# Blank rows spread over three batches and second expert weights in four pieces, in a fused gated attention and mixture-of-experts kernel

**Trace summary.** The page is one execution under the profiler, slowest core; times in us unless marked ns, Lnnn a source line. Parts: engine busy times, 40 slices in busy tenths (PEclk is TensorE's granted clock), DMA queues, the critical chain, the costliest instruction groups (busy, mean ns, idle before and its releaser), DMA issues.

```text
span 304.3 us, 7214 instructions
## 1 busy us (share of the span) xinstructions
PE 248.4 (82%) x2685; PEld 138.1 (45%) x2689; DVE 194.1 (64%) x509; ACT 159.4 (52%) x371; POOL 97.5 (32%) x224
## 2 busy tenths in 40 slices
PE   3166776768198897989999999998999878799994
PEld 1024412533034343455545565554544434389993
DVE  4696378754279996798989996788781216222221
ACT  2216644365224874575866867775679223064541
POOL 4101513472125461152454237204130312023443
PEclk9999989968779999799999999999999999999998
DMA  4559969521940014031020212411200100797100
GB/s 109 148 141 299 331 215 331 176 91 54 224 64 3 1 55 145 0 82 42 2 81 16 78 42 77 158 41 55 63 3 1 37 2 18 216 349 233 56 9 12
DMA packets 30031, 30.89 MB, mean 102 GB/s; under 512 B 5444, under 2 KB 25115, under 8 KB 29997
## 3 DMA queue, kind: packets, MB, share of 16 engines
q1 hardware_dynamic: 18029, 16.06, 19.2%
q10 hardware_dynamic: 11104, 12.78, 12.7%
q0 software_dynamic: 864, 1.59, 1.5%
HBM read 15.28 MB, written 15.42 MB: 101 GB/s over the span
## 4 chain that ended last, share of the span: by engine, by line
PE 37%; DVE 21%; DMA 11%; ACT 9%; POOL 7%; issue 7%; SPq 5%; ACTq 3%; POOLq 0%; DVEq 0%
PE psC L582 8%; PE psB L582 7%; DVE nmx L1500 6%; DMA qs<-q_parts 6%; PE psA L582 6%; DMA k_parts<-k1p 4%; PE psG L582 4%; PE psX L587 3%; PE psD L587 3%; ACT pT L1165 3%; PE psG L587 2%; POOL rstd L1711 2%; SPq L476 2%; ACTq L1203 1%; DVE stat L1273 1%
## 5 line engine op out<-in xcount | busy, mean ns | idle before, releaser
L1500 DVE TENSOR_REDUCE nmx<-psB 128x1 f32<-128x512 f32 x128 | 82.5, 678 | 20.1 <-PE psB L582 19.3
L1165 ACT ACTIVATE pT<-psA 128x512 f32<-128x512 f32 x128 | 70.8, 598 | 12.2 <-PE psA L582 11.0
L582 PE MATMUL psB<-ks,qs 112*128 112x512 bf16 x128 | 46.5, 395 | 12.4 <-DMA qs<-q_parts 10.0
L582 PE MATMUL psA<-qs,ks 115*128 115x256 bf16 x256 | 44.7, 276 | 1.2 <-ACT pT L1165 0.7
L582 PE MATMUL psC<-pT,v_live 128*32 128x256 f32 x512 | 30.9, 382 | 0.3 <-ACT ou L1175 0.3
L582 PEld LDWEIGHTS psA<-qs,ks 115*128 115x128 bf16 x256 | 21.1, 98 | 21.1 <-ACT pT L1165 8.3
L582 PEld LDWEIGHTS psB<-ks,qs 112*128 112x128 bf16 x128 | 11.3, 97 | 33.2 <-issue 13.0
L1916 POOL DMA_INDIRECT out_rows<-pT x15 | 14.8, 983 | 28.4 <-DVE pT L1608 28.1
L582 PEld LDWEIGHTS psC<-pT,v_live 128*32 128x32 f32 x512 | 15.5, 110 | 12.5 <-issue 3.6
L1212 ACT ACTIVATE pT<-psA,b_tiles 128x128 f32<-128x128 f32 x32 | 9.1, 368 | 18.4 <-PE psB L582 11.8
L582 PE MATMUL psG<-k1p,onesb 128*128 128x512 bf16 x68 | 17.3, 379 | 1.5 <-issue 1.5
(11 more groups left out here) (229 smaller groups left out, 467.2 us busy)
## 6 DMA issues: line engine op xcount, KB each, us to landing
row_dram<-ou ACTq DMA_DIRECT2D x13, 650.0 KB, 6.6
w1s<-in_L_ffn_W ACTq DMA_DIRECT2D x15, 256.0 KB
ks<-k_parts SPq DMA_DIRECT2D x16, 192.0 KB, 3.0
pT<-row_dram SPq DMA_DIRECT2D x15, 130.0 KB, 3.6
k_parts<-k1p SPq DMA_DIRECT2D x4, 384.0 KB, 3.0
qs<-q_parts SPq DMA_DIRECT2D x16, 96.0 KB, 3.2
k_parts<-k1p SPq DMA_DIRECT2D x4, 256.0 KB, 3.2
ctx_in<-in_ctx SPq DMA_DIRECT2D x4, 192.0 KB, 3.4
```

The lines of the kernel that those rows point to most:

```text
L582: return nc.tensor.matmul(o, l, r, start=start, stop=stop, **k)
L1165: nc.scalar.activation(pT[:, o:o + 512], psA[:, (i % 2) * 512:(i % 2) * 512 + 512], ACT.Exp).then_inc(*probs.step(b, f"e{g}_{i}"))
L1500: nc.vector.tensor_reduce(nmx[:, col:col + 1], psB[:, (i % 2) * 512:(i % 2) * 512 + 512], AX_X, ALU.max, negate=True).then_inc(*maxima.ste ...
```

**Old kernel.**

| what | value |
|---|---|
| time, median of 3 runs | 310.57 us (309.5 to 312.28) |
| profiled execution: its own time, its span | 306.58 us, 304.3 us |
| busy: PE, DVE, ACT, POOL | 82%, 64%, 52%, 32% of the span |
| moved by DMA | 30.89 MB, mean 102 GB/s |
| chain that ended last, by engine | PE 37%, DVE 21%, DMA 11%, ACT 9% |

**Task.**

```python
x = x + tanh(g_xattn[0]) * L0_xattn(layernorm(x), ctx)      # one head of 128
x = x + tanh(g_ffn[0])   * L0_ffn(layernorm(x))             # FP4 quantize/dequantize, gate/up/down
x = x + tanh(g_xattn[1]) * L1_xattn(layernorm(x), ctx)      # 16 heads of 8, then relu(o@W1+b1)@W2+b2
x = x + tanh(g_ffn[1])   * L1_ffn(layernorm(x))             # 8 experts, top 1

def L1_ffn(x):                                              # W1 (8,128,512), W2 (8,512,128)
    probs = softmax(x @ Wr); idx = argmax(probs)
    outs  = [gelu(x @ W1[e] + b1[e]) @ W2[e] + b2[e] for e in range(8)]
    return max(probs) * outs[idx]
```

**Patch.**

- The blank row gets a buffer of its own (blank), so the write of ou no longer waits for the 13 blank DMAs. They are issued at other steps of ScalarE's order, over batches 0 to 2 in place of 0 and 1.
- w2e is loaded in four DMAs of two experts each from ScalarE's queue, at steps of batches 2 and 3, in place of one from SyncE's queue in batch 0.
- Inside a row the token number and the gate come before the residual (x3), which starts at column D + 4.

```diff
+TOKEN, GATE, X3 = D, D + 1, D + 4
 BLANKS = 13
-BLANK_AT = [(0, "s0"), (0, "pT0"), (0, "s1"), (0, "pT1"), (0, "xqT"), (0, "gate0"), (0, "gate1"), (0, "hqT0"),
-            (0, "hqT1"), (0, "cT"), (1, "aT"), (1, "q0"), (1, "s0")]
+BLANK_AT = [(0, "hqT0"), (0, "cT"), (0, "q1"), (1, "s0"), (1, "gate0"), (1, "hqT0"), (1, "cT"), (1, "q1"), (2, "aT"),
+            (2, "s0"), (2, "gate0"), (2, "gate1"), (2, "hqT0")]
+W2_AT = [(2, "cT"), (2, "q1"), (3, "s0"), (3, "gate0")]
...
+        blank = sb("blank", [P, PAY])
...
-        blank = ou[:, 0:PAY]
-        TOKEN = 2 * D + 1
...
-            sp.dma_start(w2e[:, :].rearrange("p (e c d) -> p (e c) d", e=E, d=D),
-                         a["L1_ffn_W2"].rearrange("e (c p) d -> p (e c) d", p=P)).then_inc(ew_loaded, 16)
...
-            pe.wait_ge(ew_loaded, 16)
+            pe.wait_ge(ew_loaded, 16 * len(W2_AT))
...
-                    if g == 0 and b == 0:
-                        act.wait_ge(rows_blank, 16 * BLANKS)
...
+            def w2_first(n, b_at, name):
+                then = s[name]
+
+                def f(b):
+                    if b == b_at:
+                        e = E // len(W2_AT)
+                        act.dma_start(w2e[:, n * e * F:(n + 1) * e * F].rearrange("p (e c d) -> p (e c) d", e=e, d=D),
+                                      a["L1_ffn_W2"][n * e:(n + 1) * e].rearrange("e (c p) d -> p (e c) d", p=P)
+                                      ).then_inc(ew_loaded, 16)
+                    then(b)
+
+                s[name] = f
+
+            for n, (b_at, name) in enumerate(W2_AT):
+                w2_first(n, b_at, name)
             walk(s)
...
-                done(nc.vector.scalar_tensor_tensor(pv[:, :, D:2 * D], r3(psX[:, 0:LQ], NT), tg[:, 1:2],
+                done(nc.vector.scalar_tensor_tensor(pv[:, :, X3:X3 + D], r3(psX[:, 0:LQ], NT), tg[:, 1:2],
                                                     r3(x2b[:, :], NT), ALU.mult, ALU.add), b, "x3")
```

More of the change, by code:

```diff
@@ L1035, in _ @@
             def _(b):
-                act_ln(act, b, "d", 3, lambda t: pay[:, t * PAY + D:t * PAY + 2 * D],
+                act_ln(act, b, "d", 3, lambda t: pay[:, t * PAY + X3:t * PAY + X3 + D],
                        lambda t: pay[:, t * PAY:t * PAY + D], tact, tpool)
@@ L1248, in f @@
                         rows = row_dram[n * BLOCK:(n + 1) * BLOCK, :].rearrange("(n p) c -> p n c", p=P)
-                        act.dma_start(rows, blank.rearrange("p (o c) -> p o c", o=1).broadcast_to([P, BLOCK // P, PAY])
+                        act.dma_start(rows, blank[:, :].rearrange("p (o c) -> p o c", o=1).broadcast_to([P, BLOCK // P, PAY])
                                       ).then_inc(rows_blank, 16)
@@ L1531, in _ @@
             def _(b):
-                dve_stat(dve, b, tdve, "d", lambda t: pay[:, t * PAY + D:t * PAY + 2 * D], 3)
+                dve_stat(dve, b, tdve, "d", lambda t: pay[:, t * PAY + X3:t * PAY + X3 + D], 3)
             @step("logit")
@@ L1579, in _ @@
                 done(nc.vector.reciprocal(pmax[:, :], lsum[:, :]), b, "pmax")
-                nc.vector.tensor_scalar(pv[:, :, 2 * D:2 * D + 1], pmax[:, :].rearrange("p (t o) -> p t o", o=1),
+                nc.vector.tensor_scalar(pv[:, :, GATE:GATE + 1], pmax[:, :].rearrange("p (t o) -> p t o", o=1),
                                         tg[:, 3:4], None, ALU.mult).then_inc(*tdve.step(b, "gate"))
@@ L1607, in dve_tile @@
             dve.wait_ge(e_down, k + 1)
-            nc.vector.scalar_tensor_tensor(slot(eo, k, D), down_bank(k), slot(xg, k, PAY)[:, 2 * D:2 * D + 1],
-                                           slot(xg, k, PAY)[:, D:2 * D], ALU.mult, ALU.add).then_inc(e_out, 1)
+            nc.vector.scalar_tensor_tensor(slot(eo, k, D), down_bank(k), slot(xg, k, PAY)[:, GATE:GATE + 1],
+                                           slot(xg, k, PAY)[:, X3:X3 + D], ALU.mult, ALU.add).then_inc(e_out, 1)
         @block.vector
@@ L1898, in _ @@
                                  allow_small_or_imprecise_dtypes=True))
-            const(nc.gpsimd.memset(blank, 0.0))
+            const(nc.gpsimd.memset(blank[:, :], 0.0))
             nc.gpsimd.iota(blank[:, TOKEN:TOKEN + 1].bitcast(I32), [[0, 1]], base=T, channel_multiplier=0
```

**After the run.** Run time went up by 1.3%.

| | before | after |
|---|---|---|
| time, median of 19 runs each | 309.5 us | 312.79 us |
| ratio after / before, 95% interval | | 1.0132 (1.010 to 1.0165) |
| profiled execution: span | 304.3 us | 312.7 us |

The change makes the kernel slower, by 1.3% in the ratio and by 1.1% in the medians. The two profiled executions differ by 8.4 us, more than the medians do.

A forecast was written before the change was run, and what follows sets the result against it. Batches 0 to 2 were taken as bound by a chain from engine to engine through key and query loads and stores; -2.8 + 1.0 = -1.8 us gave 308.8 us, range 304 to 313.

The forecast's parts named there:

- Later blanks and w2e pieces fall between loads and I give them nothing.: Blanks after the five near 65 to 71 us, and the w2e pieces: forecast to fall between loads, 0 us.
- The gain of 2.8 us: Early key store, no longer behind 2 MB of w2e: 5.79 us against a median of 3.0, stage ends 2.8 us sooner.
- One us for the blanks from 66 to 74 us: Five blanks close together before the stores and loads ending at 83.43 us: 1 us taken as delay of the loads.
- The 331 GB/s taken for the fullest slice: Rate used for the five blanks, 3.25 MB: an estimated 9.8 us, from 65 to 75 us or so.
- Equal issue work: Issue work about equal: 13 blanks either way, four w2e pieces on ScalarE in place of one on SyncE.
- The moved payload columns cost nothing: New order of columns inside a row: forecast to cost nothing.
- The way to the other side: Five blanks stretch stores and loads at 72 to 83 us by 4 us: 313.8 us; slower by over 1% given 0.20.
- the part given 2 us: Within the way to the other side: later blanks stretch the loads of the next batch by 2 us.

**Why the prediction was wrong: a gain too large, and the late DMAs priced at nothing.**

The prediction was 308.8 us, a gain of 1.8 us; the kernel became slower instead (312.79 us against 309.5, ratio 1.0132). The time lies just inside the range given, 304 to 313 us, but on the other side of the kernel before. The main cause is where a few of the late DMAs leave. Moving five of the 17 (three blanks and two w2e pieces), from just ahead of stores, loads and small moves that the chain waits for to 18 to 30 us, took the ratio from 1.0132 to 0.9927 (0.9883 to 0.9971), with bytes, issues and queue unchanged; by the plain medians from 1.011 to 0.998.

- **"Later blanks and w2e pieces fall between loads and I give them nothing."** This step failed. In the two traces the change lost 4.8 us between the key parts and the query parts of batch 2. A blank left at 118.40 us, just ahead of a 6 KB move of row maxima for batch 0 and of the loads of batch 1. TensorE stood idle 1.97 us for the move and then 1.24 us for the loads, against 1.76 us in all before. From those key parts to the first scores of batch 1 it took 9.25 us, 9.1 to 9.6 in all four profiles with that blank, 7.2 to 7.7 in all four without. Two w2e pieces at 154.75 and 156.34 us held up another such move: it took 3.65 us, and 3.76 and 3.99 us in the two other profiles in which those two pieces leave there, and TensorE stood idle 1.0 to 1.4 us for it; in the five others no such wait is on the chain between 140 and 160 us. With the blanks alone back in batches 0 and 1 the ratio was 1.0054, with w2e alone back 1.007, with both back 0.9986 (own blank buffer and new row layout kept). Against the kernel with both back, late pieces alone cost 0.7% (1.0054 - 0.9986, or 2.1 us of 309.5) and late blanks alone 0.8% (1.007 - 0.9986, or 2.6 us); the sum, 4.7 us, is about the 4.5 us of both together (1.0132 - 0.9986). Each ratio is uncertain by about 0.4%, so these shares are rough. The trace ahead of the change had the places: every batch has its own stores, loads and moves on the chain, and each late issue should have been laid beside them.

- **The gain of 2.8 us** from a key store without 2 MB ahead of it was mis-sized. It was the store's time above the median, but the copy behind the store had been idle only 1.73 us for it. That copy started 8.03 us after the key parts before and 6.71 us after; from there on it waited for a TensorE product, so 1.3 us came free in these two traces and not 2.8. Of these, 0.8 us were left when the query parts of batch 0 were made (39.00 against 38.21 us). The next wait behind the one removed was the bound. Nor is the gain sure: in all six other profiles the copy waited for TensorE too, and it started 8.1 to 8.2 us after the key parts in four of them and 6.71 us in two, one of which has the 2 MB back ahead of the store.

- **One us for the blanks from 66 to 74 us** was no worse than that at the loads. From the query parts of batch 0 to its first scores it took 12.32 us before and 12.81 us after (74.16 to 86.97), and 13.50 us in the kernel with both parts undone. The load on the chain did not stretch: 3.91 us against 4.30. (The 331 GB/s taken for the fullest slice is not the fullest, which has 349; that changes little.)

- **Equal issue work** held in number and not in effect: one of the three blanks that leave close together took 1.90 us to issue on ScalarE, and the chain waited 0.85 us for the copy behind it (1.43 us in the profile with w2e back and the blanks late). **The moved payload columns cost nothing**, as forecast: the kernel that keeps the layout and the buffer, with both schedules undone, has ratio 0.9986 (0.9943 to 1.0028).

- **The way to the other side** that was named, 313.8 us by five blanks at 72 to 83 us and later ones on the next batch's loads, had the right end with mostly the wrong place: the 4 us at 72 to 83 us did not come, and the part given 2 us was the loss.

The profiles themselves differ by 8.4 us, more than the 3.3 us between the medians. Of that, 3.7 us arise ahead of the first key parts, most of them in a stretch from 23 to 32 us in which TensorE ran at half its rate in the one profile and at full rate in the other (1.94 against 1.07 us for one group). The change is not needed for it: the kernel with both parts undone, with the early DMA traffic of before, was slow until 28 us. Nor does it carry the loss: the changed kernel with 60 added matmuls, without that traffic, was fast from 23 us and still had ratio 1.0151. But the two profiles that stay slow until 32 us are the two without added matmuls that load no part of w2e before 30 us. With one profile of each kernel this may be chance; whether the late w2e prolongs the slow stretch, and so has a share in the loss, is open.

How a bulk DMA delays a small one is seen by its effect alone: the load of ks beside the blank landed 4.9 us after its issue against 3.1 us with both parts undone. The Trainium skill (DMA: Bandwidth & Descriptors, section "Queues, rings and completion order") says that each DMA engine takes turns between the queues that have work for it, a packet at a time; by that rule a load beside a bulk DMA is stretched and not shut out, and the trace agrees.

Open: after the longer wait TensorE's granted clock was at its lower level for a time (mean 0.64 from 124 to 128 us in the changed kernel), and the first matmul group behind the first scores of batch 1 took 1.94 us. This group took 1.93 to 1.94 us in all four profiles with the blank of about 118 us and 1.06 us in all four without; but the profile before lost about as much clock a little later (0.68 from 120 to 124 us and 0.89 from 124 to 128), so the clock's share of the loss is not settled. The kernel with five DMAs moved has a lower ratio than the one with both parts undone (0.9927 against 0.9986), but their intervals overlap and their plain medians give 0.998 for both, so no difference is shown.

**What to carry to other kernels.**

Bulk DMAs that nobody waits for are not free when they are spread "into the gaps": lay each issue time beside the small stores, loads and moves on the chain, and send the bulk where the chain has none, even if the DMA engines are then full (with five DMAs moved they were 91% busy from 24 to 28 us). An emptier stretch is worth only as much as the next wait behind the one that it removes. Compare several profiles by events common to all before one pair of spans is explained.

**What the runs showed of the hardware that was not expected.**

- A 6 KB move took 3.65, 3.76 and 3.99 us on the chain in the three kernels that sent 0.5 MB pieces from another engine's queue at the same moment. Before, the same move left at 147.90 us, and the matmuls from 150.17 us on that need it did not wait.
- Issues themselves can stall: the fourth blank of ScalarE's queue, sent 0.44 us behind the third, took 1.90 us to issue where the median is 0.38, and three q_parts stores on SyncE took 2.37 us beside the blanks (74.85 us) against 1.43 us before. The issue of the load of ks took 1.10 to 1.14 us in the four profiles with a blank about 1 to 2 us ahead of it and 0.35 to 0.36 us in the four without.
- TensorE's first slow stretch ended at about 23 us in three profiles, at 27 to 28 us in three and at about 32 us in two (in one of them after a short fast spell). In seven of these eight kernels the work on TensorE up to 23 us was the same. In the profiles before and after the slow rate shows in the durations and not in the granted clock, which reads 1.00 from 24 to 32 us whether the psX group takes 1.07 or 1.94 us; in the one with the short fast spell the clock shows it, with a mean of 0.50, the lower level, from 28 to 32 us. The Trainium skill (TensorE: Matmul & The Clock Gate, section "Part 1: The HAM clock gate (the "warmup" mystery)") says that the number of slow matmuls at a kernel's start changes from run to run; the traces agree.
